# Loading the adjacency matrix of a four-layer graph network: an 8-bit cast per tile, turned from the 8-bit rows, with four stage buffers

**Profiler page.** How to read it: one execution, slowest core, us unless ns; L and a number is a source line. 1 busy time by engine, 2 the same in 40 slices (tenths; PEclk the granted TensorE clock), 3 DMA queues, 4 the chain that set the end, 5 groups by cost and what they waited for, 6 DMA issues and landing times. The chain is left out here.

```text
span 2142.2 us, 35329 instructions
## 1 busy us (share of the span) xinstructions
PE 1821.1 (85%) x14464; PEld 1000.6 (47%) x14464; DVE 1032.5 (48%) x1759; ACT 875.4 (41%) x951; POOL 367.3 (17%) x97
## 2 busy tenths in 40 slices
PE   5268787389899999999999999999999586777776
PEld 4248787345444444444444444444444343444444
DVE  5777777743512221223122212221222769999997
ACT  5648778320211121113111311131112357888887
POOL 1000000300000000000000000000000007999997
PEclk9579999789999999999999999999999788999999
DMA  7511010020000000000000000000000040000000
GB/s 299 186 50 41 23 42 22 1 88 1 3 1 1 1 1 2 1 1 1 2 1 1 1 2 0 1 1 1 1 1 1 15 112 10 6 7 5 5 7 7
DMA packets 17268, 50.81 MB, mean 24 GB/s; under 512 B 3688, under 2 KB 11496, under 8 KB 13800
## 3 DMA queue, kind: packets, MB, share of 16 engines
q1 hardware_dynamic: 17136, 48.85, 6.8%
HBM read 36.91 MB, written 5.64 MB: 20 GB/s over the span
## 5 line engine op out<-in xcount | busy, mean ns | idle before, releaser
L907 PE MATMUL psum<-arena 128*128 128x512 fp8e4 x2816 | 615.2, 380 | 9.6 <-DVE arena L1390 7.5
L1283 PE MATMUL psum<-arena 128*128 128x512 f16 x2160 | 487.0, 380 | 0.0
L907 PEld LDWEIGHTS psum<-arena 128*128 128x128 f16 x2816 | 275.3, 98 | 342.2 <-issue 14.5
L1800 DVE CUSTOM_DVE_ANT_0 arena<-psum,arena 128x1024 f32<-128x1024 f32 x256 | 313.4, 1252 | 28.8 <-issue 22.8
L1283 PEld LDWEIGHTS psum<-arena 128*128 128x128 f16 x2160 | 201.6, 98 | 253.7 <-issue 27.2
L1390 DVE SCALAR_TENSOR_TENSOR arena<-psum,arena 128x512 f16<-128x512 f32 x80 | 55.3, 692 | 458.6 <-ACT arena L1480 458.6
L1847 POOL TENSOR_SCALAR arena<-arena 128x2048 uint8<-128x2048 f32 x48 | 260.6, 5436 | 89.7 <-DVE arena L1800 89.6
L1489 ACT ACTIVATE arena<-psum,arena,scales 128x512 f32<-128x512 f32 x120 | 93.3, 777 | 368.7 <-PE psum L1283 368.7
L1690 PE MATMUL psum<-arena 128*128 128x512 f16 x512 | 154.7, 390 | 93.4 <-DVE arena L1800 90.0
L601 PE MATMUL psum<-arena 128*128 128x132 f16 x2048 | 195.9, 223 | 43.3 <-DVE arena L707 24.6
L403 POOL PARTITION_ALL_REDUCE scales<-scales x5 | 1.8, 364 | 1341.1 <-DVE scales L385 1341.1
(11 more groups left out here) (198 smaller groups left out, 1720.9 us busy)
## 6 DMA issues: line engine op xcount, KB each, us to landing
arena<-in_adj_dram SPq DMA_DIRECT2D x16, 1024.0 KB, 5.9
arena<-s_rows_dram SPq DMA_DIRECT2D x8, 1024.0 KB, 5.0
arena<-arena SPq DMA_DIRECT2D x48, 128.0 KB, 2.3
parts_dram<-arena SPq DMA_DIRECT2D x1, 3392.0 KB, 11.5
arena<-parts_dram SPq DMA_DIRECT2D x1, 3392.0 KB, 13.4
arena<-in_L_WgT_dram SPq DMA_DIRECT2D x1, 2304.0 KB, 14.7
arena<-in_x_dram SPq DMA_DIRECT2D x1, 2048.0 KB, 10.4
out_dram<-arena SPq DMA_DIRECT2D x16, 128.0 KB, 1.7
```

The costliest lines, as they stand in the source:

```text
L907: mm = nc.tensor.matmul(c.psum[:, bank, :], values[:, j, k * P:(k + 1) * P], moving[b // FT][:, j, chunk * CH:(chunk + 1) * CH], start=(j ...
L1283: mm = nc.tensor.matmul(bank, mp[b][:, k, g * P:(g + 1) * P], mov, start=False, stop=(last and n == total))
L1800: nc.vector.tensor_tensor_reduce(scores[:, k % 4, at], c.psum[:, 2 * half:2 * half + 2, :].rearrange("p b n -> p (b n)"), mask[:, (k // H) ...
```

**Starting point.**

| | before |
| --- | --- |
| device time, median of 3 runs | 2146.57 us (2143.92 to 2147.04) |
| the profiled execution, its time | 2144.01 us |
| its span | 2142.2 us |
| busy: PE, DVE, ACT, POOL | 1821.1, 1032.5, 875.4, 367.3 us |
| load phase: end of the last evacuation by VectorE | 86.84 + 2.29 = 89.13 us |
| first VectorE instruction of the next phase | 90.48 us |
| granted TensorE clock, 0 to 40, 40 to 60, 60 to 120 us | 1.00, 0.72, 0.50 |
| VectorE and ScalarE busy, 60 to 80 us | 18.73 and 15.57 of 20 us |

**Task.**

```python
h = jnp.maximum(_layernorm(x, axis=-1), 0.0)
x = x + _L0_gnn_ref(h, adj, ...)     # attention: softmax over the rows of adj
h = jnp.maximum(_layernorm(x, axis=-1), 0.0)
x = x + _L1_gnn_ref(h, adj, ...)     # mask = adj > 0; deg = sum(mask, axis=1); mask @ x / max(deg, 1)
h = jnp.maximum(_layernorm(x, axis=-1), 0.0)
x = x + _L2_gnn_ref(h, adj, ...)     # A = adj; 5 gated steps, each with A @ s_in and A.T @ s_out
h = jnp.maximum(_layernorm(x, axis=-1), 0.0)
x = x + _L3_gnn_ref(h, adj, ...)     # hard attention, masked by adj
```

**Patch.** A tile is cast once, by ScalarE, to 8 bits with the row sums from the same instruction. GpSimd casts nothing, and there is no fp16 copy. TensorE turns the 8-bit rows by ordinary matmuls against the fp16 identity, into fp32 PSUM. A tile then fills four banks, so it is turned and evacuated in two halves of 1024 columns, two banks each; VectorE evacuates 24 of the 32 halves and ScalarE the other 8 (the second half of every odd tile). There are four stage buffers in place of three, so the weights are issued after four tiles.

```diff
@@ -120,27 +120,38 @@
 def load_phase(c, S):
 
     nc = c.nc
-    STAGES = 3
+    STAGES = 4
+    HALVES = 2 * NT
+    ON_ACT = tuple(n for n in range(HALVES) if n % 4 == 3)
     stage = c.view(AT_SP, [STAGES, N], I32)
-    rows16 = c.view(AT_SP + 24 * KB, [2, N], F16)
-    ON_POOL = (1, 3, 5, 7, 10)
-    kept_until = lambda t: sum(q <= t for q in ON_POOL)
     a_rows, a_cols = c.view(AT_A, [NT, N], F8), c.view(AT_AT, [NT, N], F8)
     x = c.view(AT_X, [NT, D], F32)
     adj = c.dram["adj"].rearrange("(t p) j -> t p j", p=P)
 
     adj_loaded = [c.sem(f"adj_loaded{u}") for u in range(STAGES)]
-    rows_kept_pool = c.sem("rows_kept_pool")
     x_loaded = c.sem("x_loaded")
-    rows_cast = c.sem("rows_cast")
     rows_kept = c.sem("rows_kept")
     turned = c.sem("turned")
-    cols_kept = c.sem("cols_kept")
+    cols_kept_dve, cols_kept_act = c.sem("cols_kept_dve"), c.sem("cols_kept_act")
     ident_zero, ident_made = c.sem("ident_zero"), c.sem("ident_made")
     weights = S.weights = GatedWeights(c, S)
 
     def one(steps):
         next(steps, None)
+
+    def kept_until(n):
+
+        own = sum(m <= n for m in ON_ACT)
+        return (cols_kept_act, own) if n in ON_ACT else (cols_kept_dve, n + 1 - own)
+
+    def banks_of(n):
+
+        return c.psum[:, 2 * (n % 2):2 * (n % 2) + 2, :].rearrange("p b (k i) -> p (b k) i", i=P)
+
+    def columns(n):
+
+        t, half = n // 2, n % 2
+        return a_cols[:, NT // 2 * half:NT // 2 * (half + 1), t * P:(t + 1) * P]
 
     with nc.Block() as block:
         @block.sync
@@ -149,12 +160,7 @@
                 if t == STAGES:
                     weights.sync(sp)
                 if t >= STAGES:
-
-                    sp.wait_ge(rows_cast, t - STAGES + 1)
-                    if t - STAGES in ON_POOL:
-                        sp.wait_ge(rows_kept_pool, kept_until(t - STAGES))
-                    else:
-                        sp.wait_ge(rows_kept, t - STAGES + 1 - kept_until(t - STAGES))
+                    sp.wait_ge(rows_kept, t - STAGES + 1)
                 sp.dma_start(stage[:, t % STAGES, :], adj[t]).then_inc(adj_loaded[t % STAGES], 16)
             sp.dma_start(x, c.dram["x"].rearrange("(t p) f -> p t f", p=P)).then_inc(x_loaded, 16)
             sp.wait_ge(x_loaded, 16)
@@ -162,18 +168,24 @@
         @block.scalar
         def _(act):
             steps = weights.scalar(act)
+
+            def keep(n):
+                act.wait_ge(turned, n + 1)
+                nc.scalar.activation(columns(n), banks_of(n), ACT.Copy, saturate=False).then_inc(cols_kept_act, 1)
+
             for t in range(NT):
                 one(steps)
                 act.wait_ge(adj_loaded[t % STAGES], 16 * (t // STAGES + 1))
-                if t >= 2:
-                    act.wait_ge(turned, t - 1)
-                nc.scalar.activation(rows16[:, t % 2, :], stage[:, t % STAGES, :], ACT.Copy,
-                                     accum_out=S.degree[:, t:t + 1]).then_inc(rows_cast, 1)
-                if t not in ON_POOL:
-                    nc.scalar.activation(a_rows[:, t, :], stage[:, t % STAGES, :], ACT.Copy,
-                                         saturate=False).then_inc(rows_kept, 1)
+                nc.scalar.activation(a_rows[:, t, :], stage[:, t % STAGES, :], ACT.Copy, saturate=False,
+                                     accum_out=S.degree[:, t:t + 1]).then_inc(rows_kept, 1)
+                for n in (2 * t - 2, 2 * t - 1):
+                    if n in ON_ACT:
+                        keep(n)
             for _ in steps:
                 pass
+            for n in (HALVES - 2, HALVES - 1):
+                if n in ON_ACT:
+                    keep(n)
 
         @block.gpsimd
         def _(pool):
@@ -181,35 +193,28 @@
             pool.wait_ge(ident_zero, 1)
             nc.gpsimd.affine_select(out=c.ident[:, :], in_=c.ident[:, :], compare_op=ALU.not_equal, fill=1.0,
                                     base=0, pattern=[[-1, P]], channel_multiplier=1).then_inc(ident_made, 1)
-
-            def rows(t):
-                pool.wait_ge(adj_loaded[t % STAGES], 16 * (t // STAGES + 1))
-                nc.gpsimd.tensor_copy(a_rows[:, t, :], stage[:, t % STAGES, :], saturate=False).then_inc(rows_kept_pool, 1)
-
-            for t in ON_POOL[0:4]:
-                rows(t)
             weights.split.gpsimd(pool)
-            for t in ON_POOL[4:]:
-                rows(t)
             weights.osplit.gpsimd(pool)
 
         @block.tensor
         def _(pe):
             pe.wait_ge(ident_made, 1)
 
-            def turn(t):
-                u = t % 2
-                pe.wait_ge(rows_cast, t + 1)
-                for k in range(NT):
-                    last = nc.tensor.transpose(c.bank16(2 * u + k // 8)[:, P * (k % 8):P * (k % 8 + 1)],
-                                               rows16[:, u, P * k:P * (k + 1)], c.ident[:, :])
+            def turn(n):
+                t, half = n // 2, n % 2
+                pe.wait_ge(rows_kept, t + 1)
+                if n >= 2:
+                    pe.wait_ge(*kept_until(n - 2))
+                for k in range(NT // 2):
+                    at = P * (NT // 2 * half + k)
+                    last = nc.tensor.matmul(banks_of(n)[:, k, :], a_rows[:, t, at:at + P], c.ident[:, :],
+                                            start=True, stop=True)
                 last.then_inc(turned, 1)
 
             steps = weights.tensor(pe)
             for t in range(NT):
-                if t >= 2:
-                    pe.wait_ge(cols_kept, t - 1)
-                turn(t)
+                turn(2 * t)
+                turn(2 * t + 1)
                 if t >= 1:
                     one(steps)
             for _ in steps:
@@ -219,13 +224,12 @@
         def _(dve):
             steps = weights.vector(dve)
             for t in range(NT):
-                u = t % 2
                 if t >= 1:
                     one(steps)
-                dve.wait_ge(turned, t + 1)
-                src = c.psum[:, 2 * u:2 * u + 2, :].rearrange("p b n -> p (b n)").bitcast(F16)
-                nc.vector.tensor_copy(a_cols[:, :, t * P:(t + 1) * P], src.rearrange("p (t i) -> p t i", i=P),
-                                      saturate=False).then_inc(cols_kept, 1)
+                for n in (2 * t, 2 * t + 1):
+                    if n not in ON_ACT:
+                        dve.wait_ge(turned, n + 1)
+                        nc.vector.tensor_copy(columns(n), banks_of(n), saturate=False).then_inc(cols_kept_dve, 1)
             for _ in steps:
                 pass
 
```

**Effect.** About level: a run takes 0.21% more time than it did.

The kernel with the change takes 2150.66 us (median of 13 runs, 2148.88 to 2154.43), the kernel before on the same chip 2146.45 us (13 runs, 2143.28 to 2148.92). The ratio is 1.0021, with a 95% interval of 1.0013 to 1.0030: a little slower. The profiled execution took 2152.93 us, its span is 2151.0 us.

The account below looks back on a forecast made before the run. The load phase was taken as bound by a chain through the weights, with VectorE and ScalarE waiting for each other; -3.0 us (tail) + 2.5 (later weights) gave about -0.5 us, so 2146.0 us, range 2140.5 to 2150.

Parts of the forecast that it names:

- the later phases do the same work: Phases after the load phase: they do the same work, so they add nothing to the predicted change of about -0.5 us.
- The chain through the weights: Load phase: VectorE and ScalarE wait for each other behind the weights; last evacuation at about 86.1, not 89.1, before weight delay.
- The delayed weights: Load phase: weights stand behind a fourth tile of 1.05 MB, costing 3.0 us, rather 2.5 where the rate peaks.
- The strongest way to slower: Load phase: turns wait on halved PSUM room, 0.5 us at a dozen places, 6 us, 2152; slower by over 0.2%: 0.16.
- The way to clearly faster: Waits absorb later weights, ordinary matmuls keep TensorE's full clock longer: 5 to 8 us, 2140; faster by over 0.2%: 0.24.

**Why the prediction was wrong.**

The main cause of the slowdown is not in the load phase. The change makes TensorE's program 16 instructions longer ahead of its loops, and that moves the head of the gated layer's loop from 21 to 5 instructions before the end of its 16 KB block of code. On return to the head the next block is not there in time: TensorE stands still for 0.73 to 1.0 us, and after two of the three returns its clock is granted at half for some 3 us. The kernel before with nothing but 16 idle instructions more for TensorE took 2152.92 us against 2145.27 us (ratio 1.0034, 1.0023 to 1.0046), with the same stall of 0.73 us behind the same matmul as the change. The change with 48 idle instructions more, which puts the loops' heads well inside their blocks, took 2142.04 us against 2148.26 us (ratio 0.9968, 0.9957 to 0.9980). The gaps move with the code. In the profiled executions of the eight kernels every gap behind a return stands just where the count of instructions puts the end of the block: at instruction 32, 47 or 48 of the attention loop in six kernels, and at instruction 5 of the gated loop in two. With 240 instructions left in the attention loop, and with 20 or more in the gated loop, there is none.

The step of the prediction that failed is "the later phases do the same work". They do the same work, but not in the same time. In the profiled executions the span grew by 8.8 us: the load phase gave back 0.85, the gated layer took 5.83 more, the attention layer 2.84 more, the hard attention layer 1.15 more, the mean layer 0.17 less. For the gated layer the cause is shown: 16 idle instructions on the old kernel make it 1157.25 us long, the change makes it 1157.38, and it was 1151.55. Counted from the last matmul recorded ahead of the branch to the 60th after it, the three returns took 14.61 us each before and 15.50, 17.02 and 17.30 us with the change, 0.9, 2.4 and 2.7 us more, 6.0 in all; the second and third are those with the clock at 0.50. For the attention layer the place of the code matters too: with the heads moved well inside a block it took 337.49 us on the old load phase and 336.57 us on the new one, against 340.97 and 343.81 us. But it does not account for all of the 2.84 us: the 16 idle instructions on the old kernel, which put the gaps where the change has them, cost that layer only 0.67 us. Of the 2.84 us that the change added there, half lies before the loop (its first matmul came 69.15 us after the phase began, 67.73 before), where TensorE's clock rose to full at 39.6 us into the phase and not at 37.0; of three more executions with the new load phase one shows it (39.5 us) and two do not (36.6 and 36.6 us), so it is not put down to the change. That part stays open. The 1.15 us of the hard attention layer are not explained. The medians are only 4.2 us apart and the profiled executions 8.8, so part of these single differences is chance of one execution.

Point by point:

- The chain through the weights. It was said that both engines wait for each other behind the weights, and that the phase would end 0.5 us earlier. The last evacuation ended at 88.29 us in place of 89.13, 0.84 us earlier. That was right within the scatter of one execution (the load phase took 89.8 to 90.9 us in four executions of the old one and 88.2 to 89.8 in three of the new), and so were the durations it was built from: 1.22 us for a half evacuation by VectorE against about 1.2, 1.02 us by ScalarE against about 1.0.
- The delayed weights. A fourth tile ahead of them was to cost 2.5 to 3.0 us. They landed 2.71 us later, as was said, but of this the end of the phase seems to have lost less: in the kernel with the change and 15 waits fewer, three buffers in place of four let the weights land 2.28 us earlier and the phase end 0.8 us earlier (86.11 against 86.92 us). By one execution of each the term was too large; with three buffers TensorE's clock was also lower from 20 to 26 us (0.58 of full against 1.00), which hides part of the gain.
- The strongest way to slower was named as more waits on the halved PSUM room, 2152 us. The measured time lies near it by luck. Its condition came true in part: TensorE waited 8 times, 23.2 us in all, for VectorE to empty PSUM ahead of a turn, where it had waited 3 times and 13.9 us. But these waits were not what ended last: the load phase ended earlier, not later.
- The way to clearly faster, 2140 us, was named as a clock that ordinary matmuls hold up longer. The granted clock of the load phase was 0.77 before and 0.76 with the change, so they did not. With the loops well placed the change did reach 2142.04 us, but by the loops.
- The change by itself. With TensorE's programs of equal length the new load phase against the old one reads 1.0021 against 1.0034 (16 more), 0.9968 against 0.9985 (64 more), 1.0008 against 0.9994 (1 more). The intervals overlap in each pair, and the 0.85 us of the load phase are 0.04%. The load phase's own effect is too small for these runs to show; it is seen in the traces only.

**What to carry to other kernels.**

Where a change ahead of a loop adds or removes instructions, even waits that cost nothing, compare the first microseconds after each return to the loop's head before the change is judged: here 16 instructions were worth 0.3% and hid what the change does. Both loops here with a body of over 2000 TensorE instructions gained from a head far from the end of its block of code; some idle instructions ahead of them put it there. The time lost can lie wholly in phases that the diff does not touch, so cut both traces by phase before a theory is formed.

**What the runs showed of the hardware.**

Two loops of TensorE with 2110 and 2179 recorded instructions load their code again in every pass, and the branch back took 3.3 to 5.2 us in the eight profiled executions; a loop with about 997 hardly loads again, and its branch took 0.21 to 0.24 us. The instruction queue moved 16.4 KB a packet. In the loop with matmuls of 512 columns, some 215 ns apart, TensorE stood 0.73 to 1.0 us behind the second matmul after the wait with 5 instructions left in the block at the head; with 20, 21 and 213 left it did not. In the attention loop, whose matmuls have 132 and 66 columns and issue some 45 ns apart, 32, 47 and 48 instructions left were all too few (gaps of 1.1 to 1.7 us at 32, 0.8 to 1.7 at 47, 0.65 to 1.2 at 48), and 240 were enough. So the number of instructions alone does not decide. Nor is the branch itself covered in that loop: from the last matmul of a pass to the first of the next 4.1 to 4.3 us went by before and 4.3 to 4.9 us with the change, and with 48 instructions more it was still 3.5 to 3.7 us. In all 24 returns with a gap, the first instruction of the next block came 2.9 to 3.7 us after the branch had ended. In those gaps TensorE had run out of instructions 1.6 to 2.4 us after the branch; where the instructions left and the waits among them lasted 3.5 us or more, there was no gap. The Trainium skill ("Runtime: NRT & Kernel Launch", section "Instruction fetch mechanics") calls the cost of crossing a block "mostly hidden". In this kernel it is so away from the returns (the matmuls of the gated loop before, with 11 blocks loaded in a pass, have no idle time put down to "issue") and with the head well inside a block. It is not so behind the returns with few instructions left, where a return of the gated loop cost 0.9 us more, or 2.4 to 2.7 us more when the granted clock fell from 2.4 to 1.2 GHz behind the stall.

The idle gap costs less than the clock that follows it: 0.9 us for the return at full clock, 1.5 to 1.8 us more with 3 us at half, in which 7 matmuls were done in place of 15.
